# Expert tiles whose token rows are transposed by the load

## The diff under test

The load of a tile becomes a transposing DMA that writes the columns straight into the operand of the gate and up products (XG). A second small load fetches the bookkeeping (8 bytes a row, GM). TensorE's transposes and ScalarE's copies go, and with them their PSUM tile and two semaphores. Since the load now writes what the products read, it waits for the products of the tile that used the buffer before; inside the loop it does so by the count of down products. The load of tile 2 moves behind the spreading of the biases. A row keeps its 1032 bytes.

```diff
-    ROW = 2 * D + 4
+    META = 2 * D
+    PITCH = META + 4
+    ROW = PITCH
...
-        GXf = [view(XX, q * ROW, [SUB, ROW], fp16) for q in range(2)]
...
-        XG = [view(XX, 2 * ROW + q * 2 * TS, [2, KC, TS], fp16) for q in range(2)]
+        GM = [view(XX, q * 8, [SUB, 4], fp16) for q in range(2)]
+        XG = [view(XX, 2 * PITCH + q * 2 * TS, [2, KC, TS], fp16) for q in range(2)]
...
             def load_tile(t, q, first=False):
                 row = row_of(t)
                 if not first:
-                    sp.wait_ge(s_xgt, t - 1)
                     sp.wait_ge(s_idx, t - 1)
-                sp.dma_start(GXf[q], sorted_dram[ds(row, TS), :].rearrange("(s p) d -> p s d", p=P)
-                             ).then_inc(s_rows[q], 16)
+                    if isinstance(t, int):
+                        sp.wait_ge(s_gu, t * 2 - 2)
+                    else:
+                        sp.wait_ge(s_y, t - 1)
+                sp.dma_start_transpose(XG[q].rearrange("p c k t -> p (c k) t"), sorted_dram[ds(row, TS), 0:META]
+                                       ).then_inc(s_rows[q], 16)
+                sp.dma_start(GM[q], sorted_dram[ds(row, TS), META:META + 4].rearrange("(s p) d -> p s d", p=P)
+                             ).then_inc(s_meta[q], 16)
 
             load_tile(0, 0, True)
             load_tile(1, 1, True)
-            load_tile(2, 0)
...
             sp.wait_ge(s_wlo, 2 * NCH)
+            load_tile(2, 0)
...
+            pool.sem_inc(s_y, 1)
...
-            def copy_rows(t, q):
-                act.wait_ge(s_xgt, t + 1)
-                a.copy(XG[q].rearrange("p c k t -> p (c k t)"), psXG[:, q, :, :].rearrange("p c t -> p (c t)")
-                       ).then_inc(s_xg, 1)
...
-                of = GXf[q][:, :, 2 * D:ROW]
+                of = GM[q]
...
-                dve.wait_ge(s_rows[q], nth * 16 + 16)
+                dve.wait_ge(s_meta[q], nth * 16 + 16)
...
-            def transposes(t, q, nth):
+            def gate_up(t, q, nth):
+                w = offset(t)
                 pe.wait_ge(s_rows[q], nth * 16 + 16)
-                for s in range(SUB):
-                    for c in range(2 * KC):
-                        last = t_.transpose(psXG[:, q, c, s * P:(s + 1) * P], GX[q][s][:, c // KC, c % KC, :],
-                                            identh[:, :])
-                last.then_inc(s_xgt, 1)
-
-            def gate_up(t, q):
-                w = offset(t)
-                pe.wait_ge(s_xg, t + 1)
...
             for b in range(2, B - 2):
                 fold(b)
-            transposes(0, 0, 0)
-            transposes(1, 1, 0)
             fold(B - 2)
             fold(B - 1)
...
                     t = i * 2 + 1 + q
-                    transposes(t + 1, q, i + 1)
-                    gate_up(t, 1 - q)
+                    gate_up(t, 1 - q, i + q)
                     down(t - 1, q)
```

More of the change, by code:

```diff
@@ L85, in recurrent_attention_moe @@
     FAR = -3.0e38
-    RAW = 6224
+    RAW = 6284
     CREDIT = 2
@@ L90, in recurrent_attention_moe @@
     assert TPB == 2 * TQ
-    ROW = 2 * D + 4
+    META = 2 * D
+    PITCH = META + 4
+    ROW = PITCH
+    assert ROW >= PITCH
     SHARES = ((1, 3), (4, 4), (2, 3), (4, 3))
@@ L213, in recurrent_attention_moe @@
         o = 4 * BW
[L214 to L218, removed]
-        assert SUB == 2
-        GXf = [view(XX, q * ROW, [SUB, ROW], fp16) for q in range(2)]
-        GX = [[GXf[q][:, s, 0:2 * D].rearrange("p (c k n) -> p c k n", c=2, k=KC) for s in range(SUB)]
-              for q in range(2)]
-        XG = [view(XX, 2 * ROW + q * 2 * TS, [2, KC, TS], fp16) for q in range(2)]
-        o = 2 * ROW + 4 * TS
+        SCW = ((BT - 1) * PITCH + ROW) // 2
+        SC = [view(RA, o + q * SCW, [BT, PITCH], fp16) for q in range(2)]
+        SCrow = [[view(RA, o + q * SCW + u * PITCH // 2, [ROW], fp16) for u in range(BT)] for q in range(2)]
+        assert PITCH % 4 == 0
+        stats = [view(AT, 6 * D - 64 + 32 * q, [BT, 6]) for q in range(2)]
+        meanvar = [view(AT, 6 * D - 64 + 32 * q + 24, [BT, 2]) for q in range(2)]
+        assert o + 2 * SCW <= RAW and 9 * EJ <= 6 * D - 64
+        assert SUB == 2
+        GM = [view(XX, q * 8, [SUB, 4], fp16) for q in range(2)]
+        XG = [view(XX, 2 * PITCH + q * 2 * TS, [2, KC, TS], fp16) for q in range(2)]
+        o = 2 * PITCH + 4 * TS
         SG = view(XX, o, [FC, TS])
@@ L281, in recurrent_attention_moe @@
         psGU = [PS[:, f, :].rearrange("p (m t) -> p m t", m=2) for f in range(FC)]
-        psXG = PS[:, 4:6, :].bitcast(fp16).rearrange("p b (c t) -> p b c t", t=TS)
         psY = PS[:, 6:8, :].rearrange("p b (s d) -> p b s d", d=D)
@@ L339, in recurrent_attention_moe @@
         s_rows = [sem(f"tile_rows_loaded{q}") for q in range(2)]
-        s_xgt = sem("tile_rows_transposed")
-        s_xg = sem("tile_transpose_copied")
+        s_meta = [sem(f"tile_meta_loaded{q}") for q in range(2)]
         s_gu = sem("gate_up_done")
@@ L634, in scatter @@
                 cols = gcol[:, q * BT:(q + 1) * BT, :]
-                g.tensor_copy(SC[q][:, :, 2 * D:ROW], meta[:, ds(k * BT, BT), :])
+                g.tensor_copy(SC[q][:, :, META:PITCH], meta[:, ds(k * BT, BT), :])
                 g.tensor_copy(cols, rowidx[:, ds(k * BT, BT), :]).then_inc(s_col, 1)
@@ L641, in scatter @@
                         pool.indirect_dma_start(
-                            out=sorted_dram, in_=SC[q][:, u, :], in_offset=None,
+                            out=sorted_dram, in_=SCrow[q][u], in_offset=None,
                             out_offset=bass.IndirectOffsetOnAxis(ap=gcol[:, q * BT + u, c:c + 1], axis=0)
@@ L840, in copy_out @@
             def copy_out(t, q):
-                act.wait_ge(s_y, t + 1)
+                act.wait_ge(s_y, t + 2)
                 act.wait_ge(s_yfree, t + 1)
@@ L845, in copy_out @@
                              ACT.Copy, scale=sc[:, 7:8]).then_inc(s_yb, 1)
-            copy_rows(0, 0)
-            copy_rows(1, 1)
             silu_hi(0, 0)
@@ L852, in _ @@
                     t = i * 2 + 1 + q
-                    copy_rows(t + 1, q)
                     silu_hi(t, 1 - q)
@@ L856, in _ @@
             t = NS - 2
-            copy_rows(t + 1, 0)
             silu_hi(t, 1)
@@ L1497, in _ @@
             pe.wait_ge(s_be8, 1)
-            gate_up(0, 0)
+            gate_up(0, 0, 0)
             with pe.Fori(0, (NS - 3) // 2) as i:
@@ L1501, in _ @@
                     t = i * 2 + 1 + q
-                    transposes(t + 1, q, i + 1)
-                    gate_up(t, 1 - q)
+                    gate_up(t, 1 - q, i + q)
                     down(t - 1, q)
             t = NS - 2
-            transposes(t + 1, 0, (NS - 1) // 2)
-            gate_up(t, 1)
+            gate_up(t, 1, (NS - 3) // 2)
             down(t - 1, 0)
-            gate_up(t + 1, 0)
+            gate_up(t + 1, 0, (NS - 1) // 2)
             down(t, 1)
```

## The computation

```python
xn = layernorm(x)
s = attn(xn)                      # additive attention, 16 heads, D = 256
logits = xn @ router_w            # 8 experts, top 2 of them for each token
top_vals, top_idx = top_k(logits, 2)
combine = scatter(softmax(top_vals), top_idx)
gate = silu(einsum('th,ehf->etf', xn, w1))      # h = 256, f = 512
up = einsum('th,ehf->etf', xn, w3)
expert_out = einsum('etf,efh->eth', gate * up, w2)
g = silu(einsum('te,eth->th', combine, expert_out))
out = x + s * g
```

## Where the time went without the edit

| What | Value |
|---|---|
| time, median of 3 runs | 1039.85 us |
| profiled execution, first to last instruction | 1032.4 us |
| TensorE matmuls (PE) busy | 839.9 us, 81% |
| VectorE / ScalarE / GpSimd busy | 520.6 / 465.3 / 346.6 us |
| chain that ended last, share of PE | 62% |
| of it L1464 (gate and up) / L1478 (down) / L1448 (transposes) | 36% / 18% / 3% |
| TensorE's granted clock, 332 to 895 us | 1.00 of full |
| DMA share, 332 to 895 us | about 0.25 |

### One profiled run, no edit

How to read it: one execution, slowest core, us unless ns; L and a number is a source line. 1 busy time by engine, 2 the same in 40 slices (tenths; PEclk the granted TensorE clock), 3 DMA queues, 4 the chain that set the end, 5 groups by cost and what they waited for, 6 DMA issues and landing times.

```text
span 1032.4 us, 24408 instructions
## 1 busy us (share of the span) xinstructions
PE 839.9 (81%) x7095; PEld 713.2 (69%) x7101; DVE 520.6 (50%) x1308; ACT 465.3 (45%) x718; POOL 346.6 (34%) x462
## 2 busy tenths in 40 slices
PE   1686632876457999999999999999999999956566
PEld 1564222863146999999999999999999999944443
DVE  4865756847742344343343344443344344427778
ACT  3773432443402544544444544554444454424444
POOL 1000676657760222222222222222222222225445
PEclk9656765557678999999999999999999999988999
DMA  9956238846672222222232222222322222439996
GB/s 325 311 180 224 90 132 264 272 144 211 211 212 81 65 82 61 82 61 82 65 92 68 82 61 82 61 82 61 83 69 71 62 61 61 133 111 325 378 377 224
DMA packets 123164, 147.01 MB, mean 142 GB/s; under 512 B 11176, under 2 KB 110272, under 8 KB 123008
## 3 DMA queue, kind: packets, MB, share of 16 engines
q1 hardware_dynamic: 101600, 98.56, 31.7%
q0 software_dynamic: 12960, 35.54, 9.2%
q10 hardware_dynamic: 8576, 12.58, 3.6%
HBM read 83.57 MB, written 63.07 MB: 142 GB/s over the span
## 4 chain that ended last, share of the span: by engine, by line
PE 62%; POOL 11%; DMA 8%; issue 8%; DVE 5%; SPq 3%; ACT 1%; ACTq 1%; POOLq 0%; DVEq 0%
PE PS L1464 36%; PE PS L1478 18%; POOL sorted_dram L641 9%; PE PS L1448 3%; DMA xn_both_ways<-xt_dram 3%; PE PS L1375 2%; DMA xn_both_ways<-_attn_hidden_states_dram 2%; DMA sorted_dram<-work,gcol 1%; DMA xn_both_ways<-y_dram 1%; PE PS L1353 1%; PE PS L1365 1%; DMA work<-xs_dram 1%; POOL xn_both_ways L680 1%; DVE xn_both_ways L1260 1%; PE PS L1521 1%
## 5 line engine op out<-in xcount | busy, mean ns | idle before, releaser
L1464 PE MATMUL PS<-xn_both_ways,weights 128*128 128x256 f16 x3408 | 383.6, 273 | 1.6 <-issue 1.6
L1464 PEld LDWEIGHTS PS<-xn_both_ways,weights 128*128 x3408 | 330.5, 98 | 39.1 <-issue 2.1
L1213 DVE SCALAR_TENSOR_TENSOR xn_both_ways<-PS,sc,xn_both_ways 128x512 f32<-128x512 f32 x142 | 106.6, 751 | 273.0 <-ACT xn_both_ways L834 273.0
L834 ACT ACTIVATE xn_both_ways<-PS,sc 128x512 f32<-128x512 f32 x142 | 97.6, 687 | 249.3 <-PE PS L1464 249.2
L1478 PE MATMUL PS<-weights,xn_both_ways 128*128 x1704 | 197.7, 273 | 0.4 <-DVE xn_both_ways L1218 0.4
L1478 PEld LDWEIGHTS PS<-weights,xn_both_ways 128*128 128x128 f16 x1704 | 166.6, 98 | 20.1 <-issue 0.7
L661 POOL DMA_INDIRECT y_dram<-xn_both_ways,gcol x142 | 136.8, 963 | 86.1 <-POOL gcol L657 60.2
L641 POOL DMA_INDIRECT sorted_dram<-work,gcol x128 | 131.0, 1024 | 49.3 <-issue 35.4
L657 POOL CAST gcol<-idxf 128x2 uint32<-128x2 f32 x71 | 13.1, 184 | 375.8 <-ACT xn_both_ways L844 372.0
L1218 DVE TENSOR_TENSOR xn_both_ways<-xn_both_ways 128x512 f16<-128x512 f32 x142 | 97.5, 686 | 6.2
L838 ACT CAST xn_both_ways<-xn_both_ways 128x512 f16<-128x512 f32 x142 | 87.1, 613 | 22.2 <-DVE xn_both_ways L1213 22.2
(11 more groups left out here) (219 smaller groups left out, 773.7 us busy)
## 6 DMA issues: line engine op xcount, KB each, us to landing
xn_both_ways<-sorted_dram SPq DMA_DIRECT2D x71, 258.0 KB, 3.0
xn_both_ways<-y_dram SPq DMA_DIRECT2D x64, 256.0 KB, 5.0
weights<-in_L_ffn_w_dram ACTq DMA_DIRECT2D x24, 512.0 KB, 6.7
xn_both_ways<-_attn_hidden_states_dram SPq DMA_DIRECT2D x16, 512.0 KB, 6.0
xs_dram<-work SPq DMA_DIRECT2D x16, 512.0 KB, 4.6
work<-xs_dram SPq DMA_DIRECT2D x16, 512.0 KB, 4.3
xt_dram<-xn_both_ways SPq DMA_DIRECT2D x8, 1024.0 KB, 8.7
out_dram<-xn_both_ways SPq DMA_DIRECT2D x32, 256.0 KB, 5.3
```

The source lines that it names most:

```text
L834: a.activation(SG[:, 2 * h:2 * h + 2, :], PS[:, 2 * h:2 * h + 2, 0:TS], ACT.Silu, scale=sc[:, 2:3]).then_inc(s_sg, 1)
L1213: v.scalar_tensor_tensor(SG[:, 2 * h:2 * h + 2, :], PS[:, 2 * h:2 * h + 2, TS:2 * TS], sc[:, 6:7], SG[:, 2 * h:2 * h + 2, :], ALU.mult, AL ...
L1464: last = t_.matmul(psGU[f][:, m, :], WR[:, ds(w + at, P)], XG[q][:, xl, kc, :], start=n == 0, stop=n == 3 * KC - 1)
```

## Expected

The prediction took TensorE to set the pace where the change acts, and summed 1039.85 - 32 (transposes in the loop) - 6 (head) = about 1002 us, range 994 to 1050.

## Timing with the edit

Change in run time: -3.7%.

The kernel after takes 999.89 us (median; 997.69 to 1002.54) against 1039.96 us before (1038.62 to 1040.13). The ratio is 0.9633, 95% interval 0.96 to 0.9666: 40 us less. The two profiled executions span 995.8 and 1032.4 us, 36.6 us apart; the traces do not place the other 3.5 us of the two medians. The profiled execution after is the run of 997.69 us, 1.9 us above its span; by the same 1.9 us the profiled execution before would have taken about 1034 us (an estimate), less than any of its four timed runs.

The account below looks back on a forecast made before the run.

Parts of the forecast that it names:

- ScalarE's copy is off the path: Expert loop: VectorE and ScalarE have idle time, so the copy that ScalarE loses gives no gain.
- The head: Ahead of the loop: folds no longer stand behind the first load, the first product waits for the load alone; 6 us.
- counted under the loop: Expert loop: without the next tile's eight transposes, 71 tiles give back 0.45 us each, about 32 us.
- The load's duration: Transposing load of a tile: an estimated 5.5 us (3.0 plain plus 2.5 for more packets), hidden within 7.86 us free.
- The bookkeeping load has slack: Small load behind the transposing load: it only feeds the row indices, which have slack; no cost counted.
- The other side: Loop with a much slower load: at 12 us, 9.9 us a tile, about 1150 us; slower by over 0.2%: chance 0.27.

## Review

### Why the prediction was right, and which of its sizes was off

**The main cause.** The kernel is faster because TensorE, which sets the pace of the expert loop, no longer spends 0.45 us a tile on transposes: a tile takes 7.86 us instead of 8.31, exactly the 5.24 and 2.62 us of its products. With eight transposes a tile put back as work that nobody reads, the kernel took 1031.82 us; timed beside it, the kernel before took 1036.81 us, and the kernel after with idle copies on ScalarE alone took 1000.46. So 31 of the 36 us in that comparison are TensorE's own time. In the two traces the loop, counted from the end of the second gate/up group, is 30.5 us shorter (578.64 to 548.18): 68 tiles of 0.45 us, as the transposes of the first three tiles stand ahead of it.

**ScalarE's copy is off the path.** The prediction gave it no gain, and that held: with copies of 1.0 us a tile put back on ScalarE alone the kernel took 1000.46 us, against 999.89 without them.

**The head.** The prediction counted 6 us, since the folds no longer stand behind the first load. The traces show 8.4 us from the issue of the first load to the end of the second gate/up group; 1.3 us of these are the transposes of three tiles at 0.45 us, which the prediction had counted under the loop, so about 7.1 us stand against its 6. With the old load and only the order changed, that stretch was 5.6 us shorter and the kernel took 1029.22 us against 1036.81. So the order alone, without any transposing load, has most of the head's gain. The rest comes with the transposing load: without transposes the first product needs the first tile's rows alone, and starts 3.37 us after the issue instead of 5.67. The gain would have been 1.8 us larger but for the clock, which the prediction did not think of: TensorE waits 2.32 us for the load, and the first two groups then take 12.32 us instead of 10.48, at a granted clock that falls to 0.50. By the Trainium skill ("TensorE: Matmul & The Clock Gate", part 1 on the clock gate) the array drops to half rate when it idles and gets the full rate back by activity; the trace of the kernel after agrees, 0.50 after the wait and 1.00 from 322 us on. But the length of the wait alone did not decide it: with idle transposes or idle copies put back, TensorE waited 3.83 and 3.48 us at the same place, and the clock stayed at 1.00.

**The load's duration was the term that was mis-sized.** The prediction took 5.5 us from issue to landing: 3.0 us of the plain load, and 2.5 us for giving an engine 64 packets instead of 16 at 52 ns, the mean of all packets of that queue. The number of packets was right: the trace has 1024 of 256 B a tile, 64 an engine. Their price was not: such a packet took 19.5 ns, and the packets of 1032 B that it replaces took 75 ns, so the queue's packet time grew by only 0.26 us a tile. With each load released one down product later, so that nothing hid it, the way from release to product was 3.63 us. The mistake did no harm because both values are under the 7.86 us that are free. By the Trainium skill ("Advanced Engine Details and Errata", section on the X-bar transpose on TRN2) a transposing load is as fast as a regular one. The trace nearly agrees: at the head 3.4 us passed from issue to the first product, and 2.7 us from the issue of the plain load of the same rows to the first transpose (311.33 to 314.05); but issuing it keeps SyncE 1.25 us instead of 0.40.

**The bookkeeping load has slack**, as forecast: this second small load feeds the result row numbers, and in the loop VectorE's work on them waits for GpSimd (64.6 us in 68 tiles from 330 to 860 us), not for that load.

**What the sum left out.** Against the forecast of 32 + 6 = 38 us the traces have 30.5 in the loop and 8.4 at the head, 38.9 together. The first tile's load was issued 1.1 us later in the profiled execution and the tail took 1.2 us more, which leaves 36.6 us. That the forecast of 1002 us came within 2.1 us of 999.89 is in part luck: the medians are 40 us apart where the traces are 36.6, and the kernel before alone had medians of 1039.96 and 1036.81 us in the two comparisons. The other side, a slower kernel by a load of 12 us, did not arise; how the loop would behave with a load longer than 7.86 us was not tried.

### What to carry to other kernels

Where TensorE has no idle time, look for work of its own that only moves data: here it went to a DMA at no cost to the loop, as the release of the buffer and the load fit into one period, 3.63 us against 7.86. Time a load by exposing it, not by the mean packet of its queue: 52 ns was the mean of all packets, while those of 256 B took 19.5 ns and those of 8 B 8.6 ns. And look for what stands behind a wait in an engine's queue: moving independent work ahead of it took 5.6 us off the head in the trace, and 7.6 us off the median, with the plain load kept.

### What the runs showed of the hardware

- A wait can cost TensorE more than its length. With every load exposed, 3.63 us a tile, the gate/up group behind the wait took 7.08 us instead of 5.40 in the timeline, at a granted clock of 0.66 (550 to 555 us): 248 us of waiting brought 92 us of slower matmuls. A single wait does not always do it: at the head one of 2.32 us was followed by a granted clock of 0.50, and two of 3.48 and 3.83 us, in the kernels with idle work put back, by 1.00.
- A transposing load of 256 rows of 512 fp16 numbers moves as 1024 packets of 256 B, 19.5 ns each, where the plain load of the same rows moved 256 packets of 1032 B, 75 ns each: 1.25 us against 1.20 us of each of 16 engines.
- The profile's page counts 64.95 MB read from HBM after, against 83.57 before, though the queue moves the same bytes (98.57 and 98.56 MB). The difference, 18.62 MB, fits 71 tiles of 262,144 bytes (18.61 MB): so the transposing loads seem to be missing from that count, and by the bytes of the queue no traffic was saved.
